# First image pairs on ScalarE's DMA queue, and the second performer's weights loaded and prepared in another place

## The diff under test

ScalarE's queue issues pairs 0 to 3, as the first thing that ScalarE does after the slots' margins are zeroed. SP issues both performers' weights one after the other and then pairs 4 to 31. TensorE and VectorE prepare the second performer inside the loop over pairs, at p = 0, ahead of the first projection. The folded products move from PSUM bank 5 to bank 6, since bank 5 holds sums by then.

```diff
-        def load_pair(sp, p):
+        def load_pair(eng, p):
             slot, to = slots[:, p % SLOTS, :, :], slot_in[p % 4]
             ...
@@ block.sync
                 if st.stage == 1:
                     sp.wait_ge(zeroed, 1)
-                    for p in range(SLOTS):
-                        load_pair(sp, p)
-            for p in range(SLOTS, NPAIR):
+            for p in range(4, NPAIR):
                 load_pair(sp, p)
@@ block.scalar
         def _(act):
+            act.wait_ge(zeroed, 1)
+            for p in range(4):
+                load_pair(act, p)
             act.wait_ge(const_set, 1)
@@ dve_prepare (and its matmul in pe_prepare)
-                nc.vector.tensor_copy(dst, psum[0:rows, 5, 2 * M * c:2 * M * (c + 1)])...
+                nc.vector.tensor_copy(dst, psum[0:rows, 6, 2 * M * c:2 * M * (c + 1)])...
@@ dve_one
             for p in range(-AHEAD, NPAIR + 2):
+                if p == 0:
+                    dve_prepare(dve, two)
@@ block.vector
             dve_set1(dve)
-            dve_prepare(dve, two)
             dve_one(dve)
@@ pe_one
             for p in range(-AHEAD, NPAIR + 2):
+                if p == 0:
+                    pe_prepare(pe, two)
+                    pe.wait_ge(w["folded_copied"], one.nk + two.nk + 2)
+                    pe.wait_ge(w["mlp_set"], 2)
@@ block.tensor
             pe_prepare(pe, one)
-            pe_prepare(pe, two)
-            pe.wait_ge(w["folded_copied"], one.nk + two.nk + 2)
-            pe.wait_ge(w["mlp_set"], 2)
             pe_one(pe)
```

More of the change, by code:

```diff
@@ L367, in counted_in_one @@
             return {"rstd": 2 * NBATCH, "kqsq": 2 * NPAIR, "xd": 2 * NPAIR, "w_set": 2, "taps": 0}.get(name, NPAIR)
-        def load_pair(sp, p):
+        def load_pair(eng, p):
             slot, to = slots[:, p % SLOTS, :, :], slot_in[p % 4]
             if p >= 4:
-                sp.wait_ge(to, 48 * (p // 4))
+                eng.wait_ge(to, 48 * (p // 4))
             if p >= SLOTS:
-                sp.wait_ge(k["main"], 4 * (p - SLOTS) + 4)
+                eng.wait_ge(k["main"], 4 * (p - SLOTS) + 4)
             src = a["x"][2 * p:2 * p + 2, :, :].rearrange("n p t -> p n t")
-            sp.dma_start(slot[0:2 * PIX, 0:2, 0:XCOLS], src).then_inc(to, 16)
-            sp.dma_start(slot[2 * PIX:P, 0:2, 0:T1], src[EMB:2 * PIX, :, S1:XCOLS]).then_inc(to, 16)
-            sp.dma_start(slot[:, 2, 0:T1], a["x"][2 * p:2 * p + 2, 0:EMB, S1:XCOLS]).then_inc(to, 16)
+            eng.dma_start(slot[0:2 * PIX, 0:2, 0:XCOLS], src).then_inc(to, 16)
+            eng.dma_start(slot[2 * PIX:P, 0:2, 0:T1], src[EMB:2 * PIX, :, S1:XCOLS]).then_inc(to, 16)
+            eng.dma_start(slot[:, 2, 0:T1], a["x"][2 * p:2 * p + 2, 0:EMB, S1:XCOLS]).then_inc(to, 16)
         def store_group(sp, j, par):
@@ L992, in dve_prepare @@
                 dst = st.wcat[:, c, WK:WK + 2 * M] if c < st.nk else st.bias[:, WK:WK + 2 * M]
-                nc.vector.tensor_copy(dst, psum[0:rows, 5, 2 * M * c:2 * M * (c + 1)]).then_inc(w["folded_copied"], 1)
+                nc.vector.tensor_copy(dst, psum[0:rows, 6, 2 * M * c:2 * M * (c + 1)]).then_inc(w["folded_copied"], 1)
             nc.vector.tensor_scalar(st.w1c[:, :], st.w1[:, :], st.cols[:, 0:1], None, ALU.mult).then_inc(w["mlp_scaled"], 1)
@@ L1491, in pe_prepare @@
                     at = 2 * M * c + M * s
-                    last = nc.tensor.matmul(psum[0:rows, 5, at:at + M], turned[:, c, s * rows:(s + 1) * rows],
+                    last = nc.tensor.matmul(psum[0:rows, 6, at:at + M], turned[:, c, s * rows:(s + 1) * rows],
                                             st.wT[:, :], start=True, stop=True)
```

## The program it belongs to

```python
def _performer(x, n1g, n1b, kqvw, kqvb, projw, projb, n2g, n2b, w1, b1, w2, b2, wrand):
    h = _ln(x, n1g, n1b)
    kqv = h @ kqvw + kqvb
    k, q, v = (kqv[..., :EMB], kqv[..., EMB:2 * EMB], kqv[..., 2 * EMB:])
    kp, qp = (_prm_exp(k, wrand), _prm_exp(q, wrand))
    D = jnp.einsum('btm,bm->bt', qp, jnp.sum(kp, 1))[..., None]
    kptv = jnp.einsum('btd,btm->bdm', v, kp)
    y = jnp.einsum('btm,bdm->btd', qp, kptv) / (D + 1e-08)
    y = v + (y @ projw + projb)
    h2 = _ln(y, n2g, n2b)
    return y + (jax.nn.gelu(h2 @ w1 + b1, approximate=False) @ w2 + b2)

def _forward(x, a1, a2, proj_w, proj_b):
    t = _unfold(x, 7, 4, 2)
    t = _performer(t, *a1)                 # 441 tokens of 147 values per image
    ...
    t = _unfold(t, 3, 2, 1)
    t = _performer(t, *a2)                 # 121 tokens of 576 values
    ...
```

## Where the time went without the edit

| | |
|---|---|
| time, median of 3 runs | 1371.72 us (1367.24 to 1372.01) |
| profiled execution, its own time | 1371.18 us |
| its span | 1369.4 us |
| granted TensorE clock, mean | 0.926 |
| PE busy | 1118.6 us (82%) |
| DVE busy | 926.5 us (68%) |
| ACT busy | 643.9 us (47%) |
| POOL busy | 454.9 us (33%) |

### Profiler output for the unedited kernel

How to read it: one execution, slowest core, us unless ns; L and a number is a source line. 1 busy time by engine, 2 the same in 40 slices (tenths; PEclk the granted TensorE clock), 3 DMA queues, 4 the chain that set the end, 5 groups by cost and what they waited for, 6 DMA issues and landing times.

```text
span 1369.4 us, 23882 instructions
## 1 busy us (share of the span) xinstructions
PE 1118.6 (82%) x7504; PEld 873.7 (64%) x7504; DVE 926.5 (68%) x4028; ACT 643.9 (47%) x1605; POOL 454.9 (33%) x411
## 2 busy tenths in 40 slices
PE   2059999999986895899999656798898889989876
PEld 1036777777765563666666435687787778878865
DVE  2025666666664896788888523687779788879972
ACT  0014444444433687456565345454554455446431
POOL 1003343443343674111112422243434343434421
PEclk9989999999998798899999776799999999999987
DMA  3402222221000000000000010000000000000000
GB/s 107 117 19 57 67 75 67 63 76 48 1 1 1 0 1 0 1 1 0 0 0 1 28 44 1 1 5 6 3 6 3 6 4 6 3 6 3 7 7 5
DMA packets 20888, 28.97 MB, mean 21 GB/s; under 512 B 3759, under 2 KB 20208, under 8 KB 20786
## 3 DMA queue, kind: packets, MB, share of 16 engines
q1 hardware_dynamic: 20786, 27.84, 6.9%
HBM read 26.01 MB, written 1.82 MB: 20 GB/s over the span
## 4 chain that ended last, share of the span: by engine, by line
PE 39%; issue 21%; DVE 19%; SPq 8%; POOL 7%; ACT 4%; DMA 1%; POOLq 0%; DVEq 0%; ACTq 0%
PE psum L1555 7%; PE psum L1551 5%; DVE work L1032 3%; PE psum L1782 3%; SPq L377 3%; POOL late L565 2%; DVE work L1139 2%; DVE late L1379 2%; PE psum L1667 2%; PE psum L1591 2%; DVE late L1367 2%; PE psum L1775 2%; DVE late L1299 2%; PE psum L1681 2%; PE psum L1715 2%
## 5 line engine op out<-in xcount | busy, mean ns | idle before, releaser
L1510 PE MATMUL psum<-a_wcat,work 128*121 128x258 f32 (+1 forms) x640 | 168.2, 400 | 30.5 <-DVE work L1139 30.5
L565 POOL TENSOR_TENSOR late<-late,kmask 96x648 f32<-96x648 f32 x88 | 116.1, 1330 | 171.6 <-ACT late L861 171.3
L1032 DVE SCALAR_TENSOR_TENSOR work<-psum,rstd,work 126x256 f32<-126x256 f32 x256 | 108.7, 479 | 89.5 <-PE psum L1555 89.4
L1510 PEld LDWEIGHTS psum<-a_wcat,work 128*121 128x121 f32 (+1 forms) x640 | 110.6, 187 | 70.1 <-issue 35.7
L1555 PE MATMUL psum<-work,late 128*126 128x256 f32 x512 | 128.1, 393 | 0.0
L1555 PEld LDWEIGHTS psum<-work,late 128*126 128x126 f32 x512 | 91.5, 189 | 32.8 <-issue 22.0
L694 ACT ACTIVATE work<-work 126x512 f32<-126x512 f32 x64 | 40.6, 634 | 151.2 <-DVE work L1032 151.2
L1782 PE MATMUL psum<-late 96*108 96x216 f32 x528 | 106.2, 351 | 0.0
L1782 PEld LDWEIGHTS psum<-late 96*108 96x108 f32 x528 | 92.2, 177 | 5.1
L471 POOL TENSOR_TENSOR y_mem<-work 126x512 f32<-126x512 f32 x32 | 40.5, 1267 | 147.3 <-DVE work L1064 147.3
L1379 DVE MATCH_REPLACE8 late<-late 108x36 f32<-108x36 f32 x528 | 87.8, 182 | 0.0
(11 more groups left out here) (219 smaller groups left out, 2739.6 us busy)
## 6 DMA issues: line engine op xcount, KB each, us to landing
late<-in_x SPq DMA_DIRECT2D x32, 346.5 KB
late<-in_x SPq DMA_DIRECT2D x32, 220.5 KB
late<-in_x SPq DMA_DIRECT2D x32, 110.2 KB
out<-late SPq DMA_DIRECT2D x22, 81.0 KB
work<-in_wqkv SPq DMA_DIRECT2D x2, 436.5 KB
y_mem<-in_a_w SPq DMA_DIRECT2D x1, 480.0 KB
y_mem<-in_pw SPq DMA_DIRECT2D x1, 480.0 KB
work<-in_wproj SPq DMA_DIRECT2D x2, 168.0 KB
```

Source lines behind the costliest of these rows:

```text
L565: nc.gpsimd.tensor_tensor(fr.kx[:, half, :].rearrange("p (i h t) -> p i h t", i=GI, h=6), keys.broadcast_to([HALF, GI, 6, T3]), kept.broad ...
L1032: last = nc.vector.scalar_tensor_tensor(out=z1[p % 2][0:NT1, 2 * c + i, 0:NW], in0=psum[0:NT1, 2 * i + h, at:at + NW], scalar=rstd1[b % 2] ...
L1510: last = nc.tensor.matmul(psum[0:st.nt, c, 0:columns], patches(st, xbuf[par], c, kk), st.wcat_all[0:rows, kk, 0:columns], start=(kk == 0), ...
```

## Measured

Run time went down by 2.6%.

The changed kernel takes 1334.73 us (median of four, 1333.53 to 1337.25) against 1371.36 us before: 36.6 us less, a ratio of 0.9741 with a 95% interval of 0.9716 to 0.9767. The kernel before has a fourth run by now, hence 1371.36 for 1371.72. The profiled execution took 1333.62 us, its span is 1331.8 us, the mean granted clock 0.929 (0.926 before).

The account below looks back on a forecast made before the run. Loading was taken to bound the kernel where the change acts. The first projection at 26.5 + 12.4 + 13.7 = 52.6 us came 54 us earlier; less 3 us, 1371.7 - 51 = 1320.7 us. Predicted 1321 us, range 1311 to 1336.

Parts of the forecast that it names:

- The main cause of the gain: Before the first projection: TensorE idle for 59.93 us, as the second performer's vectors stand in SP's queue behind ten image pairs.
- Pair 5 should have landed by 36 us, in time for its sums: Start of the first stage: with two queues loading, pair 5 lands by 36 us, so the sums take 12.4 us.
- The 3 us taken off because the first weights land later: Start: ScalarE's transfers share the DMA engines with the first weights, which land later; 3 us off the 54 us gain.
- The 13.7 us for TensorE's part of the preparation: Second performer's preparation on TensorE, behind the first six pairs' sums: 13.7 us, counted in full before the first projection.
- the lead is kept to the end: After the first projection: pairs come every 6.2 us, the stage uses them near 10 us each, so 51 us stay won.
- The sum itself: First projection's start: tiles and first square at 26.5 us, sums 12.4, preparation 13.7, so 52.6 us instead of 106.56.
- The route named as the weaker case: Pair loads: if both queues together move no more than one did, pair 5 lands near 50 us, about 41 us won.
- The route to a slower kernel: First stage: TensorE's clock drops to 0.74, the stage grows by 102 us, kernel about 1422 us; slower by over 0.5%: 0.02.

## Looking back

### Why the prediction was right in direction and 14 us too low

Forecast were 1321 us, in a range of 1311 to 1336; measured were 1334.7 us, just inside it. The forecast gain was 51 us and the measured one 36.6.

The main cause of the gain was named rightly. The second performer's weights stood in SP's queue behind ten image pairs, and TensorE idled for 59.9 us. With the loads reordered and the preparation moved, but every pair still on SP's queue, the kernel took 1338.2 us against 1371.9 us for the kernel before: 33.7 us less. The reordered loads are what gained. With all the new loads but the preparation where it was before, the kernel took 1325.9 us, 46.0 us less, so the preparation's new place cost about 9 us. No run has the new order of the loads alone, with the preparation first and all pairs on SP.

- **"Pair 5 should have landed by 36 us, in time for its sums" is the step that failed.** It took two queues to load about twice as fast as one. In fact pair 3 landed at 45.4 us, pair 5 in the 3 us after about 46 us (its packets in the trace; its square starts at 48.7 us), and the sums of the first six pairs took 22.1 us (34.0 to 56.2 us) instead of 12.4. The reason is that each pair's third transfer, with two images outermost, runs at 49 GB/s with a DMA share of 0.13, with SP's queue alone and with both together, and sets most of a pair's 6.2 us. Splitting that transfer by image, so that 64 partitions stand outermost, took the changed kernel from 1334.7 to 1323.3 us, and gave the kernel before 1335.2 us with no reordering at all. That the second queue adds little agrees with the Trainium skill, "DMA: Bandwidth & Descriptors", section "Issuing engines are not separate DMA queues": transfers run on the same 16 DMA engines whichever engine starts them. It was worth 3.5 us here, with intervals that overlap.
- **The 3 us taken off because the first weights land later were too few.** They landed at 17.1 us instead of 9.9 us, 7.2 us later. With the split made, ScalarE's queue cost 5 to 7 us (1323.3 us with it, 1318.4 us on another chip with all pairs on SP; ratios 0.9644 and 0.9596), and the first weights landed at 16.6 against 10.0 us.
- **The 13.7 us for TensorE's part of the preparation held as a size:** it took 11.8 us (56.16 to 67.94 us), and 13.4 to 13.8 us in the five variants. The sum counted it in full behind the sums, and so it came. That TensorE would stand idle ahead of the sums of the late pairs, where the preparation fits, was not foreseen: prepared first, the kernel took 1325.9 us.
- The terms add up: sums from 34.0 us on instead of 26.5 us, 22.1 us of sums, 11.8 us of preparation, and the first projection starts at 67.9 us, 38.6 us before the old 106.56 us. That the lead is kept to the end held within a microsecond: the span fell by 37.6 us.
- The sum itself, 26.5 + 12.4 + 13.7 = 52.6 us, was right for a kernel whose first weights and pairs come in time. With the third transfer split and all pairs on SP the first projection started at 52.6 us and the kernel took 1318.4 us. So the forecast of 1321 us was the time of a kernel without the two delays that the change met.
- The route named as the weaker case, both queues moving no more than one, with pair 5 near 50 us and 41 us won, is what happened, less 4 us. From 25 to 45 us the changed kernel moved 1.76 MB with two queues, and the kernel before 2.12 MB with one. The trace before already showed why: the queue that one pair holds for about 6.2 us moved 49 GB/s for some 4.6 us of that time, a level that a second queue did not raise.
- The route to a slower kernel, a lower clock in the first stage, did not come about: 0.96 was granted from 68 to 110 us, and the mean was 0.929 against 0.926.

### What to carry to other kernels

When a load stream looks slow, cut the DMA view into slices shorter than one transfer: a flat rate at a share near 0.1 beside bursts at 0.9 was here one transfer on few engines. Its outermost size is then worth a trial before the queue or the order: the split alone gave as much as the whole reordering. Before a queue is added for bulk data, ask what small transfer on the other queue stands at the head of the critical path. And before work is moved behind other work, ask what the other work waits for: here TensorE waited for pairs that came late, and the preparation, which needed none of them, filled such a wait when it stood ahead (about 9 us less).

### What the runs showed of the hardware that was not expected

- One transfer with an outermost size of 2 ran at 49 GB/s and a DMA share of 0.13. With it split in two, 64 partitions outermost, the whole stream of pairs went at about 250 GB/s with no flat stretch left, against 106 GB/s on average in the kernel before (2.12 MB from 25 to 45 us).
- The time to issue says where a queue backs up: on SP the first transfer of a pair issued in 0.43 us while the queue was short and in about 5.0 us behind slow third transfers. With those split and all pairs on SP it took 0.59 us or less for all ten pairs at the start.
- In all seven kernels (the one before, the changed one and five variants) TensorE's granted clock left its upper level (1.00, 2.4 GHz) for part of the start, at another place in each, once TensorE had taken up sums or preparation after its waits. In slices of 5 us the kernel before was granted 0.63 to 0.68 from 90 to 110 us, the changed one 0.77 and 0.89 from 65 to 75 us. Windows of the changed kernel with the transfer split (us, busy time of PE, PEld, DVE, ACT, POOL, then clock, DMA share, GB/s):

```profile
45.00:55.00 10.00, 9.09 (x48) 6.21 (x40) 4.82 (x23) 0.98 (x1) 5.75 (x2) 1.00 0.01 2
55.00:70.00 15.00, 13.16 (x60) 10.27 (x60) 6.15 (x22) 1.50 (x2) 0.00 (x0) 0.66 0.00 0
70.00:110.00 40.00, 39.65 (x282) 28.29 (x280) 27.78 (x61) 18.66 (x42) 15.16 (x10) 1.00 0.28 75
```

From 63.3 to 67 us the clock was 0.50 (1.2 GHz), and eight of the first projection's matmuls took 3.71 us there; the next eight of their kind took 1.92 us. Why the clock falls there was not tried. From the first projection to the end of the first stage (GpSimd's first clearing behind it) the seven kernels took between 334.3 and 337.5 us, 335.1 before and 337.1 after the change, so this part moves the time by up to 3 us, for a reason that was not tried, and differences of one or two microseconds between the variants are not read.
